# Cross attention rotated across the sequence boundary, value matmuls grouped by four items

## The diff under test

TensorE now makes the scores of items 0 and 1 of the next sequence in step 26 of this one, after the last query projection and ahead of the last output projection; VectorE takes their maxima in the same step. For the first sequence both happen ahead of the loop. The value matmuls come four items at a time, in every fourth step (8, 12, 16, 20), and the transposed probabilities have eight slots rather than four. The groups in ORDER stand at other steps: o0 moves from 17 to 14, q0' from 15 to 16, Ti3 from 22 to 19, o2 from 25 to 23, o3 from 27 to 29. The table steps of normalisation, scaling, splitting and results are shifted with them.

```diff
-    ORDER = [(1, "C0'"), (1, "C1'"), (3, "K0'"), (5, "V0'"), (9, "Th0'"), (10, "Th1'"),
-             (10, "Ti0"), (12, "Th2'"), (13, "Th3'"), (14, "Ti1"), (15, "q0'"), (17, "o0"), (18, "Ti2"),
-             (19, "q1'"), (20, "q2'"), (21, "o1"), (22, "Ti3"), (24, "q3'"), (25, "o2"), (27, "o3")]
+    ORDER = [(1, "C0'"), (1, "C1'"), (3, "K0'"), (5, "V0'"), (9, "Th0'"), (9, "Ti0"), (10, "Th1'"),
+             (10, "Th2'"), (12, "Ti1"), (13, "Th3'"), (14, "o0"), (16, "q0'"), (17, "Ti2"), (19, "q1'"),
+             (19, "Ti3"), (20, "q2'"), (23, "o1"), (23, "o2"), (25, "q3'"), (29, "o3")]
     AHEAD_OF_LOOP = ["C0", "C1", "Th0", "Th1", "Th2", "Th3", "K0", "V0", "q0", "q1", "q2", "q3"]
     SPLIT_BEFORE = ["q0", "q2"]
     LAST_STEP = 29
-    STATS_STEP, NORMALISE_STEP = 4, 8
-    INVERT_STEP, SCALE_STEP = {6: 0, 10: 1, 14: 2, 18: 3}, {11: 0, 15: 1, 19: 2, 23: 3}
-    SPLIT_STEP, RESULT_STEP = {12: 0, 16: 1, 20: 2, 24: 3}, {19: 0, 23: 1, 27: 2, 29: 3}
+    FIRST_PAIR_STEP = 26
+    STATS_STEP = 4
+    NORMALISE_STEP = 7
+    INVERT_STEP = {6: 0, 10: 1, 14: 2, 18: 3}
+    SCALE_STEP = {10: 0, 15: 1, 19: 2, 23: 3}
+    SPLIT_STEP = {12: 0, 17: 1, 20: 2, 22: 3}
+    RESULT_STEP = {19: 0, 23: 1, 25: 2, 29: 3}
     G = len(ORDER)
 
     def order_of(after):
@@ -155,7 +159,7 @@
         k_diag = sb("k_diag", [P, 2, K, F, L])
         v = sb("v", [P, 2, D])
         minus_top = sb("minus_top", [P, 4, F])
-        prob, probT = sb("prob", [P, 4, F, L]), sb("probT", [P, 4, F, P])
+        prob, probT = sb("prob", [P, 4, F, L]), sb("probT", [P, 8, F, P])
         total, reciprocal, inverse = sb("total", [P, 2, HEADS]), sb("reciprocal", [P, 2, HEADS]), sb("inverse", [P, 2, D])
         inverseT, oT = sb("inverseT", [P, 2, D]), sb("oT", [P, 2, D])
         oT_hi, oT_lo = sb("oT_hi", [P, K, S], F32R), sb("oT_lo", [P, K, S], F32R)
@@ -390,18 +394,21 @@
                 for h in range(F):
                     f = slice(m * P + h * DH, m * P + (h + 1) * DH)
                     mm = pe.matmul(o_bank[q % 2][h * DH:(h + 1) * DH, m * P:(m + 1) * P], v[0:L, p, f],
-                                   probT[0:L, i % 4, h, :], start=True, stop=True)
+                                   probT[0:L, i % 8, h, :], start=True, stop=True)
                 if m == K - 1:
                     mm.then_inc(o_sum_done, 1)
 
             def step(n, p, after):
-                pe.wait_ge(neg_done, n + 1)
                 for t in range(LAST_STEP + 1):
-                    if t < ITEMS:
+                    if 2 <= t < ITEMS:
                         scores(n, p, t)
-                    if LAG_PV < t <= ITEMS + LAG_PV and t % 2 == 0:
-                        weighted_values(n, p, t - LAG_PV - 1)
-                        weighted_values(n, p, t - LAG_PV)
+                    if t == FIRST_PAIR_STEP and after:
+                        pe.wait_ge(neg_done, n + 2)
+                        scores(n + 1, 1 - p, 0)
+                        scores(n + 1, 1 - p, 1)
+                    if LAG_PV + K <= t + 1 <= ITEMS + LAG_PV and t % K == 0:
+                        for i in range(t - LAG_PV - K + 1, t - LAG_PV + 1):
+                            weighted_values(n, p, i)
                     if LAG_T <= t < ITEMS + LAG_T:
                         transposed_probs(n, t - LAG_T)
                     for g, label in groups(t, after):
@@ -417,6 +424,9 @@
                 fill(label, 0, 0, g, None)
             for b in range(2):
                 pe.wait_ge(gen_free[b], len(AHEAD_OF_LOOP) // 2)
+            pe.wait_ge(neg_done, 1)
+            scores(0, 0, 0)
+            scores(0, 0, 1)
             over_sequences(pe, NS, step)
 
         @block.scalar
@@ -452,7 +462,7 @@
 
             def copied_probs(n, i):
                 act.wait_ge(t_done, n * ITEMS + (i + 5))
-                act.activation(probT[0:L, i % 4, :, :], t_bank[i % 2][0:L, :].rearrange("l (f t) -> l f t", f=F), ACT.Copy)\
+                act.activation(probT[0:L, i % 8, :, :], t_bank[i % 2][0:L, :].rearrange("l (f t) -> l f t", f=F), ACT.Copy)\
                    .then_inc(probT_done, 1)
 
             def step(n, p, after):
@@ -557,8 +567,11 @@
 
             def step(n, p, after):
                 for t in range(LAST_STEP + 1):
-                    if t < ITEMS:
+                    if 2 <= t < ITEMS:
                         minus_tops(n, t)
+                    if t == FIRST_PAIR_STEP and after:
+                        minus_tops(n + 1, 0)
+                        minus_tops(n + 1, 1)
                     if 2 <= t < ITEMS + 2:
                         totals(n, t - 2)
                     if t in INVERT_STEP:
@@ -593,6 +606,8 @@
                     dve.wait_ge(set_up, 1)
                 dve.wait_ge(gen_done, g + 1)
                 consume(label, 0, 0, g, None, 1)
+            minus_tops(0, 0)
+            minus_tops(0, 1)
             over_sequences(dve, NS, step)
```

## The computation

```python
q = layernorm(x) @ W_Q + b_Q;  k = ctx @ W_K + b_K;  v = ctx @ W_V + b_V      # split into 16 heads
sim = einsum('bhqd,bhkd->bhqk', q, k) / sqrt(32);  sim = where(mask, -big, sim)
attn = softmax(sim);  x = x + einsum('bhqk,bhkd->bhqd', attn, v) @ W_O + b_O
# then x = x + two local layers (layernorm(x)), not touched
```

## Baseline

| what | value |
|---|---|
| median of three runs | 3602.68 us |
| the profiled execution | 3606.64 us, its span 3605.0 us |
| TensorE busy | 94% of the span |
| VectorE, ScalarE, GpSimd busy | 46%, 35%, 25% |
| mean granted TensorE clock | 0.973 of full speed |
| TensorE's scores in the cross attention | from 50.1 us to 547.5 us of the span |
| that stretch for one of its eight sequences | about 62 to 64 us |

### Its profile

One profiled execution on the slowest core, in us unless ns is written; L12 is line 12 of the kernel. 1 busy time (PEld: TensorE's weight loads), 2 busy tenths in 40 slices (PEclk: granted clock), 3 DMA queues, 4 the chain that ended last, 5 costly groups with the idle time before them and its releaser, 6 DMA issues. The chain is left out here.

```text
span 3605.0 us, 54170 instructions
## 1 busy us (share of the span) xinstructions
PE 3390.5 (94%) x18464; PEld 2578.4 (72%) x18464; DVE 1670.1 (46%) x3634; ACT 1265.7 (35%) x3140; POOL 893.5 (25%) x785
## 2 busy tenths in 40 slices
PE   7988987999999959999999979999999699999998
PEld 5666665777777747777777757777776577777776
DVE  4555555556556544333332255555655433333332
ACT  4445454555555511111111145555554111111111
POOL 2112114444444442000000054444443610000000
PEclk9989998999999979999999989999999799999999
DMA  2111112000000032000000020000000411111100
GB/s 82 53 59 37 49 47 101 25 25 25 25 27 25 13 110 60 30 30 24 18 18 30 12 90 28 25 25 25 25 27 24 125 32 30 30 30 30 29 13 12
DMA packets 105985, 137.27 MB, mean 38 GB/s; under 512 B 21994, under 2 KB 50650, under 8 KB 105708
## 3 DMA queue, kind: packets, MB, share of 16 engines
q1 hardware_dynamic: 101100, 125.29, 10.6%
q0 software_dynamic: 4608, 8.39, 1.5%
HBM read 83.33 MB, written 50.33 MB: 37 GB/s over the span
## 5 line engine op out<-in xcount | busy, mean ns | idle before, releaser
L19 PE MATMUL up_mlp<-hT_hi_mlp,w_hi_mlp 128*128 128x512 f32 (+1 forms) x1408 | 562.6, 400 | 15.1 <-DVE hT_lo_mlp L1401 11.0
L20 PE MATMUL up_mlp<-hT_lo_mlp,w_hi_mlp 128*128 128x512 f32 (+1 forms) x1408 | 560.0, 398 | 0.0
L21 PE MATMUL up_mlp<-hT_hi_mlp,w_lo_mlp 128*128 128x512 f32 (+1 forms) x1408 | 559.7, 397 | 0.0
L1409 DVE SCALAR_TENSOR_TENSOR u_mlp<-up_mlp,b_col_mlp,gelu_mlp 128x512 f32<-128x512 f32 (+1 forms) x176 | 132.1, 751 | 882.2 <-ACT gelu_mlp L1352 882.2
L1352 ACT ACTIVATE gelu_mlp<-up_mlp,b_col_mlp 128x512 f32<-128x512 f32 (+1 forms) x176 | 120.9, 687 | 1023.2 <-PE up_mlp L21 1023.2
L963 ACT ACTIVATE prob_att<-score_att,low_att 128x384 f32<-128x384 f32 (+2 forms) x512 | 273.5, 534 | 240.4 <-DVE low_att L1033 189.1
L1033 DVE CUSTOM_DVE_ANT_0 score_att<-s_bank_att,mask_att,rnorm_att 128x384 f32<-128x384 f32 (+2 forms) x512 | 247.1, 514 | 237.8 <-PE s_bank_att L875 176.1
L19 PE MATMUL gen_att<-w_hi_att,hT_hi_att 128*128 128x512 f32 x768 | 320.3, 417 | 13.6 <-issue 9.7
L19 PEld LDWEIGHTS up_mlp<-hT_hi_mlp,w_hi_mlp 128*128 128x128 f32 (+1 forms) x1408 | 261.9, 186 | 91.5 <-DVE hT_lo_mlp L1401 14.5
L21 PEld LDWEIGHTS up_mlp<-hT_hi_mlp,w_lo_mlp 128*128 128x128 f32 (+1 forms) x1408 | 261.7, 186 | 69.6
L20 PEld LDWEIGHTS up_mlp<-hT_lo_mlp,w_hi_mlp 128*128 128x128 f32 (+1 forms) x1408 | 262.1, 186 | 67.1
(11 more groups left out here) (154 smaller groups left out, 5948.1 us busy)
## 6 DMA issues: line engine op xcount, KB each, us to landing
z_att<-z SPq DMA_DIRECT2D x16, 1024.0 KB, 5.7
y<-z_att SPq DMA_DIRECT2D x64, 256.0 KB, 2.0
y_mlp<-y SPq DMA_DIRECT2D x16, 1024.0 KB
w_raw_mlp<-in_L_ffn_w_dram SPq DMA_DIRECT2D x60, 256.0 KB, 3.7
x_cross<-in_x_dram SPq DMA_DIRECT2D x8, 1024.0 KB, 5.6
out_dram<-x_cross SPq DMA_DIRECT2D x32, 256.0 KB, 2.0
z<-z_cross SPq DMA_DIRECT2D x32, 256.0 KB, 2.1
z<-y_mlp SPq DMA_DIRECT2D x32, 256.0 KB, 2.2
```

The costliest lines, as they stand in the source:

```text
L19: pe.matmul(out, lhs_hi, rhs_hi, start=first, stop=False)
L20: pe.matmul(out, lhs_hi, rhs_lo, start=False, stop=False)
L21: return pe.matmul(out, lhs_lo, rhs_hi, start=False, stop=last)
L1409: dve.scalar_tensor_tensor(out=u[0:r, :], in0=bank[pair_of(p, place(c, last))][0:r, :], scalar=b1_col[0:r, 0, c:c + 1], in1=gelu[0:r, :], ...
```

## A guess before measuring

The prediction took TensorE to bound the cross attention, idling mainly at sequence boundaries where scores wait for exponentials. Its terms, 24 + 7 + 3 - 4 = 30 us off, gave 3573 us; likeliest 3574 us, range 3561 to 3591 us.

## On the chip

New time over old: 0.9875, so faster.

The kernel after takes 3558.76 us in the median of four executions (3549.51 to 3563.0) against 3603.05 us before: 44.3 us less, a ratio of 0.9875 with a 95% interval of 0.9854 to 0.9895. The prediction was 3574 us, with 3561 to 3591 us as its range. From the third scores of one sequence to those of the next TensorE took 64 to 73 us before, and takes 59 to 63 us after.

What follows compares the result with a forecast made beforehand.

Steps and rivals of the forecast that it cites:

- the boundary gap: At the seven boundaries between sequences TensorE idles before the third scores: 3.71 us in straight code, 6.78 us at loop edges.
- some 3 us would stay at a loop edge: At each loop edge late maxima on VectorE hold the fifth scores: 3 us left there, half a microsecond at other boundaries.
- 24 us of gaps given back: At the sequence boundaries, 35.2 us of idle time less 11 us that stays: 24 us off.
- three loop edges: Of seven boundaries, four in straight code and three at loop edges, 14.8 + 20.3 = 35.2 us of idle time.
- the moved groups: Groups placed at other steps of the sequence: charged with 4 us of new waits.
- the value runs: Value matmuls in runs of four items: 32 runs fewer, 6 us, of which half turns into waits: 3 us off.
- The second step: the clock: Behind the seven gaps, 2 to 3 us at half speed cost over 1 us each: 7 us off.

## Review

### Why the kernel is 44 us faster, and where the prediction went wrong

**Main cause.** TensorE no longer stands idle at the boundaries between sequences, and so its clock hardly falls behind them. The first two scores of a sequence, their maxima and exponentials used to run in a chain with nothing beside them; now they run under the last output projection. In the traces the seven gaps made 32.4 us (3.7 to 3.9 us five times, 6.8 us twice); after, 0.65 to 1.5 us is the longest wait at a boundary in straight code, and 2.7 and 2.8 us stay at the two loop edges. With only the pair of scores moved, and one result on VectorE a step earlier, the kernel took 3576 us against 3606 us before: 30 of the 44 us. Its stage had 21.2 us less idle time and 14.2 us less for half speed, nearly all that the whole change has (22.3 and 13.9 us).

**Second cause.** The other 15 us came with the new places of the groups and the value runs of four items, and they lie neither in listed waits nor in the clock. From the kernel with the pair and the early result to the whole change the stage shortened by 14.9 us: 1.1 us of idle time, 0.3 us more for half speed, and 14.1 us in time in which TensorE counts as busy. With the pair put back into its old steps and all else kept, the kernel took 3582 us and still gained 24 us on before. The two causes overlap: these 24 us and the 30 us of the pair with its early result would make 54, not 44.

**What was right.** The prediction named the boundary gap as the bound, forecast that the pair would close it, and that some 3 us would stay at a loop edge, where VectorE starts late (2.8 and 2.7 us measured). It booked 24 us of gaps given back. The scores' waits for exponentials fell by 27.1 us, and new waits of 4.8 us net took some of it, near the 4 us that it charged: 22.3 us of idle time came back. It counted three loop edges where there are two, which changes its 24 us by 0.3 us.

**The step that failed: the moved groups and the value runs.** The prediction booked the moved groups at 4 us lost and the value runs at 3 us won, 1 us lost together. On top of the pair with its early result they won 15 us, and that difference of 16 us is about the size of the whole miss (30 us forecast, 44 us measured). The new order alone took 3584 us, 19 us less than before. It took away TensorE's waits for normalised rows and for sums of x (6.5 us, against 2.6 us of new ones), its boundary gaps are a little shorter (3.46 and 6.0 us), and the busy time of its stage is 6.6 us shorter; which instructions those 6.6 us belong to was not traced. It also holds what the pair needs. With the pair alone (3583 us) the gap at boundaries in straight code went, and another of 2.7 to 3.1 us came behind the first value run of the next sequence, three times, each with the clock down behind it: the load of the next input waited for the last store, and that store in its queue for the result of tile 2. Moving that result ahead of the last sum was worth about a further 9 us and brought the waits of VectorE for the load from 9.5 us to 1.3 us. The prediction did not look at this path.

Of the value runs the prediction had 6 us, half of them turned into waits. In the traces a value run of 16 matmuls takes 0.57 us and one of 32 takes 1.01 us, which saves 0.13 us for each pair joined. Entering a run costs 0.09 us (0.22 us from the matmul that adds the mask to the next start, rather than 0.13), and leaving it some 0.07 us (the transposes behind it take 0.50 us to the next start, not 0.43). That is 0.29 us for each of 32 runs, 9.3 us. Behind the new order the busy time fell by 8.6 us more with runs of four than without them, and 3.5 us of new waits went against it. Made alone, the runs of four brought nothing: 3601 us, ratio 0.9997, with 4.9 us of new waits. So the prediction was right that much of this gain turns into waits. The Trainium skill, TensorEngine Tiling (Array Packing), "Key Properties", says that a change of tiling mode drains TensorE. The value matmuls use 32 columns where their neighbours use 77 or 128, and the 0.09 and 0.07 us at their borders agree with it, though no run here separates a drain from another cost at the border.

**The second step: the clock.** The prediction booked 7 us, as "2 to 3 us at half speed" behind each gap, over 1 us each. By the granted clock each fall cost 1.5 to 6.5 us, 18.3 us together, of which 13.9 us came back. A fall can cost that much because dense work follows a boundary: behind the gap at 252 us the key projection, 32 matmuls that take 3.7 us at full speed, took 6.95 us, all at a granted clock of 0.50, the 1.2 GHz level. The prediction read one pair of score matmuls at 1.40 us and did not follow the rows to where their length fell back to 0.68. That the fall hangs on the idle time was shown by filling the gap: with 14 matmuls that nothing reads ahead of the third scores, the five falls at boundaries in straight code vanished, the clock stayed at 1.00 there, and the kernel of before took 3584 us instead of 3603 us, with more work in it. The Trainium skill, TensorE: Matmul & The Clock Gate, in its section "What's actually happening", says that half rate is the default state and that activity releases it; the filled gap agrees, with 18.3 us of half speed cut to 3.4 us.

That the forecast for the pair still came out, 24 + 7 = 31 us against 30 us measured with the early result, is luck in part. The clock gave 7 us more than booked, idle time 3 us less, and the busy time of the stage grew by 5.3 us, for which nothing was booked and which no trace here explains.

**What stays open.** The early result was not tried without the pair, nor the whole change with value runs of two items, so the 15 us are not split between the order and the runs by any median. Nor is it known what decides whether a fall costs 1.5 or 6.5 us: gaps of the same 3.70 us did either in one execution, at 117 and at 252 us. The cost of half speed is thus in part the luck of the profiled execution: the mean granted clock was 0.980 in that of the kernel after and 0.977 to 0.979 in its other three. The filled gap gained 17 us in the median where its stage shows 10.5 us.

### What to carry to other kernels

Price an idle gap of TensorE as its length plus what the clock takes behind it; sum the busy time at a low granted clock behind every gap, not the first slow instruction, before a gap is called worth its microseconds. A gap that cannot be closed can be filled: matmuls that nothing reads, in it, gained 17 us here. Groups that move to other steps need a sum of their own, with the waits that they end as well as those that they make: here they and the value runs were booked at 1 us lost and won 15 us. When a stage is pulled forward, look at what loads were timed to it: the next input's load hung on the last store and on a result made before it, and held back about 9 of 30 us until that result was moved.

### What the runs showed of the hardware

In the changed stage TensorE's clock fell to half behind idle gaps of 3.5 to 6.8 us and also behind every gap of 2.7 to 3.1 us, and not behind those up to 1.7 us. The cost of one fall ranged from 1.5 to 6.5 us of time. Filling a 3.7 us gap with 3.5 us of matmuls kept it at full speed. A value run of 32-column matmuls has a fixed cost of about 0.29 us on top of 0.44 us for each 16 matmuls.
